# Decays projected among queries, keys and values, with beta in a bank of its own, in a decoder layer

### What does this kernel compute?

```python
q = silu(_dconv(x @ Wq, cqw, cqb))            # _dconv: causal, 4 taps
k = silu(_dconv(x @ Wk, ckw, ckb)) * DK ** (-0.5)
v = silu(_dconv(x @ Wv, cvw, cvb))
a = sigmoid(x @ Wa + ba)                      # decays
beta = sigmoid(x @ Wb + bb)

def step(S, ins):
    qt, kt, vt, at, bt = ins
    err = jnp.einsum('bhvk,bhk->bhv', S, kt) - vt
    Sn = at[..., None] * S - bt[..., None, None] * err[..., None] * kt[:, :, None, :]
    return Sn, jnp.einsum('bhvk,bhk->bhv', Sn, qt)
```

### Which lines change?

Beta goes to bank 7 and is projected after two units; its sigmoid's and the square root's tables are loaded ahead by activations whose result nobody reads. Each head's units come in the order keys, queries, values. The decay of head h is projected into bank 6 after units 2h and 2h+1, and ScalarE copies it with its bias. The sigmoid of the decays is taken in eight pieces of 64 tokens for all heads: the first at unit 18, the others in the recurrence. GpSimd works out the first chunk's decay tables after the keys of six heads. The first grams use bank 6.

```diff
+ORDER = (1, 0, 2)
+FRONT = [("unit", 0), ("unit", 1), ("beta", 0), ("decay", 0)] + [
+    item for h in range(1, H) for item in (("unit", 2 * h), ("unit", 2 * h + 1), ("decay", h))] + [
+    ("unit", u) for u in range(2 * H, 3 * H)]
+SPREADS = {3: (0,), 4: (1,)} | {3 * h + 1: (h,) for h in range(2, H)}
+DECAY_BANK, BETA_BANK, EARLY_GRAMS = 6, 7, 6
+SPAN = 2 * CH
+SIGMOID_AT, TABLES_AFTER = 18, 6
+SIGMOIDS = {0: 1, 1: 2, 5: 3, 9: 4, 13: 5, 17: 6, 21: 7}
...
@@ gpsimd
             for h in range(H):
+                if h == TABLES_AFTER:
+                    pool.wait_ge(decay_ready, 1)
+                    work_out_decays(nc.gpsimd, me, 0, 0)
+                    work_out_decays(nc.gpsimd, me, 0, 1)
                 pool.wait_ge(beta_spread_kept, h + 1)
-                pool.wait_ge(silu_ready, 3 * h + 2)
+                pool.wait_ge(silu_ready, 3 * h + 1)
...
@@ scalar
-            act.wait_ge(constants_ready, 9)
+            act.wait_ge(constants_ready, 4)
+            nc.scalar.activation(unread[:, 0:1], eps_col[:, 0:1], ACT.Sqrt)
             act.wait_ge(moments_ready, NT)
             nc.scalar.activation(std[:, 0:NT], mv[:, 0:NT, 1], ACT.Sqrt, bias=eps_col[:, 0:1]).then_inc(std_ready, 1)
+            nc.scalar.activation(unread[:, 1:2], eps_col[:, 0:1], ACT.Sigmoid)
...
+            def keep_decay(h):
+                act.wait_ge(decay_projected, h + 1)
+                nc.scalar.activation(A[:, h], PS[:, DECAY_BANK, :], ACT.Identity, bias=cw[:, h, 15:16]).then_inc(decay_copied, 1)
+
+            def decay_sigmoid(part):
+                act.wait_ge(decay_copied, H)
+                tokens = A[:, :, part * SPAN:(part + 1) * SPAN]
+                nc.scalar.activation(tokens, tokens, ACT.Sigmoid).then_inc(decay_ready, 1)
...
-            decay_units(0, 3)
+            for u in range(3 * H + 1):
+                h, q = u // 3, ORDER[u % 3]
+                if u % 2 == 0 and 0 < u <= 2 * H:
+                    keep_decay(u // 2 - 1)
+                if u == SIGMOID_AT:
+                    decay_sigmoid(0)
+                if u == 3 * H:
+                    decay_ends(0)
+                for n in SPREADS.get(u, ()):
+                    act.wait_ge(beta_spread, n + 1)
+                    nc.scalar.activation(KB[:, n // HG, :, n % HG], PS[:, BETA_BANK, :], ACT.Copy).then_inc(beta_spread_kept, 1)
+                if h < H:
+                    ...
+                if u == 1:
+                    beta_sigmoid()
+                if u >= 2:
+                    activate(u - 2)
+
             own_gram(0)
-            decay_units(3, 4)
             own_gram(1)
-            decay_units(4, 5)
+            activate(3 * H - 1)
             act.wait_ge(pickers_ready, 1)
             later_gram(0, 0)
-            decay_units(5, 6)
             later_gram(0, 1)
-            decay_units(6, H)
-            act.wait_ge(decay_ready, H)
-            decay_ends(0)
...
                 errors_turned(m)
+                if m in SIGMOIDS:
+                    decay_sigmoid(SIGMOIDS[m])
...
@@ tensor
+            for kind, u in FRONT:
+                if kind == "beta":
+                    project_beta()
+                elif kind == "decay":
+                    wait(pe, decay_copied, u)
+                    project_unit(WEIGHTED.index((kind, u)), DECAY_BANK, decay_projected)
+                else:
+                    for n in SPREADS.get(u, ()):
+                        ...
+                    wait(pe, conv_ready, u - 5)
+                    project_unit(WEIGHTED.index((kind, u)), u % 6, qkv_projected)
...
-            decay_units(0, 3)
+            pe.wait_ge(decay_copied, H)
             pe.wait_ge(beta_keys_ready, H)
-            pe.wait_ge(conv_ready, 3 * H)
-            pe.wait_ge(silu_ready, 3 * H)
+            pe.wait_ge(silu_ready, 3 * H - 1)
             own_gram(0)
             own_gram(1)
+            pe.wait_ge(pickers_ready, 1)
+            pe.wait_ge(conv_ready, 3 * H - 1)
+            dots_first(0)
             later_gram(0, 0, 2)
-            later_gram(0, 1, 2)
-            decay_units(6, H)
-            pe.wait_ge(decay_ready, H)
-            pe.wait_ge(pickers_ready, 1)
-            dots_first(0)
             dots_first(1)
             dots_second(0)
+            later_gram(0, 1, 2)
             dots_first(2)
...
@@ vector
-            dve.wait_ge(decay_ready, H)
-            me.did(nc.vector.memset(X, 0.0))
-            dve.wait_ge(decay_ones_ready, 2 * HALF)
-            work_out_decays(nc.vector, me, 0, 0)
-            work_out_decays(nc.vector, me, 0, 1)
+            me.link(nc.vector.memset(X, 0.0))
             build_dots(0)
             build_dots(1)
+            dve.wait_ge(silu_ready, 3 * H)
```

More of the change, by code:

```diff
@@ L64 @@
 BQ = 4 * QUAD
+ORDER = (1, 0, 2)
+FRONT = [("unit", 0), ("unit", 1), ("beta", 0), ("decay", 0)] + [
+    item for h in range(1, H) for item in (("unit", 2 * h), ("unit", 2 * h + 1), ("decay", h))] + [
+    ("unit", u) for u in range(2 * H, 3 * H)]
+WEIGHTED = [item for item in FRONT if item[0] != "beta"]
+SPREADS = {3: (0,), 4: (1,)} | {3 * h + 1: (h,) for h in range(2, H)}
[3 more added lines that the diff above has]
+SIGMOIDS = {0: 1, 1: 2, 5: 3, 9: 4, 13: 5, 17: 6, 21: 7}
 def wait(eng, sem, value):
@@ L127, in decoder_layer @@
         own_s = sb("own_s", [P, C])
+        unread = sb("unread", [P, 4])
         SCR = 22976
@@ L165, in decoder_layer @@
         GM = cut(2 * GN * 2 * HG * REACH).rearrange("p (u g y h t) -> p u g y h t", u=2, g=GN, y=2, h=HG)
+        at[0] = max(at[0], projections_end)
         GS = cut(2 * 2 * NP * 2 * C).rearrange("p (u y j t) -> p u y j t", u=2, y=2, j=2 * NP)
-        at[0] = max(at[0], projections_end)
         pick = cut(C * P).rearrange("p (s c) -> p s c", s=C)
@@ L315, in decoder_layer @@
         decay_projected = sem("decay_projected")
+        decay_copied = sem("decay_copied")
         decay_ready = sem("decay_ready")
@@ L436, in decoder_layer @@
         out_tiles = out.rearrange("b (i p) d -> p (b i) d", p=P)
-        A_BANKS = (6, 7, 2)
         QL = C + 2
@@ L481, in _ @@
             sp.dma_start(cw[:, :, :], conv_pack).then_inc(small_loaded, 16)
[L483 to L486, removed]
+            for at_, (kind, u) in enumerate(WEIGHTED):
+                if at_ >= RING:
+                    before, done = WEIGHTED[at_ - RING]
+                    wait(sp, qkv_projected if before == "unit" else decay_projected, done + 1)
+                sp.dma_start(wh[:, at_ % RING], w_qkva[u // 3 * 3 + ORDER[u % 3] if kind == "unit" else 3 * H + u]
+                             ).then_inc(weights_loaded[at_ % RING], 16)
             sp.dma_start(wg_early, w_gate[:, 0:2]).then_inc(gate_weights_loaded, 16)
@@ L649, in _ @@
             inverse(0)
+            pool.wait_ge(silu_ready, 3 * H)
             for m in range(NBLK):
@@ L662, in _ @@
                         wait(pool, decay_ends_kept, o)
+                        wait(pool, decay_ready, (o + 1) // 2 + 1)
                         work_out_decays(nc.gpsimd, me, o + 1, 0)
@@ L734, in _, with beta_sigmoid @@
         def _(act):
-            act.wait_ge(constants_ready, 9)
+            act.wait_ge(constants_ready, 4)
+            nc.scalar.activation(unread[:, 0:1], eps_col[:, 0:1], ACT.Sqrt)
             act.wait_ge(moments_ready, NT)
             nc.scalar.activation(std[:, 0:NT], mv[:, 0:NT, 1], ACT.Sqrt, bias=eps_col[:, 0:1]).then_inc(std_ready, 1)
+            nc.scalar.activation(unread[:, 1:2], eps_col[:, 0:1], ACT.Sigmoid)
+            act.wait_ge(constants_ready, 9)
             act.wait_ge(small_loaded, 64)
[L740 to L743, removed]
+            def beta_sigmoid():
+                act.wait_ge(beta_projected, 1)
+                nc.scalar.activation(betaT[:, :, :], PS[0:H, BETA_BANK:BETA_BANK + B, :], ACT.Sigmoid,
+                                     bias=bb_sb[:, 0:1]).then_inc(beta_sigmoid_ready, 1)
+                nc.scalar.activation(unread[:, 2:3], eps_col[:, 0:1], ACT.Silu)
+                act.wait_ge(beta_sigmoid_ready, 1)
+                nc.scalar.mul(betaT[:, :, :], betaT[:, :, :], S2).then_inc(beta_ready, 1)
+            def keep_decay(h):
[5 more added lines that the diff above has]
+                nc.scalar.activation(tokens, tokens, ACT.Sigmoid).then_inc(decay_ready, 1)
             def activate(u):
-                n, q = u // 3, u % 3
+                n, q = u // 3, ORDER[u % 3]
                 dst = (KQ[:, 1, n, 1:L + 1], KQ[:, 0, n, 0:L], VO[:, n])[q]
@@ L751, in activate @@
                 nc.scalar.activation(dst, acc[:, u % 4], ACT.Silu).then_inc(silu_ready, 1)
[L753 to L765, removed]
             def own_gram(p):
@@ L770, in own_gram @@
                 wait(act, own_gram_masked, p - 1)
-                nc.scalar.activation(raw[:, p % 2], PS[:, GRAM_BANK, 0:2 * HG * 2 * C], ACT.Copy).then_inc(own_gram_kept, 1)
+                nc.scalar.activation(raw[:, p % 2], PS[:, EARLY_GRAMS if p < 2 else GRAM_BANK, 0:2 * HG * 2 * C],
```

(66 more changed lines are left out.)

### What did one profiled run look like?

One profiled execution on the slowest core, in us unless ns is written; L12 is line 12 of the kernel. 1 busy time (PEld: TensorE's weight loads), 2 busy tenths in 40 slices (PEclk: granted clock), 3 DMA queues, 4 the chain that ended last, 5 costly groups with the idle time before them and its releaser, 6 DMA issues.

```text
span 735.5 us, 11868 instructions; the slowest of 8 cores (729.0 to 735.5 us)
## 1 busy us (share of the span) xinstructions
PE 601.2 (82%) x3684; PEld 404.9 (55%) x3688; DVE 486.7 (66%) x1377; ACT 323.9 (44%) x816; POOL 326.6 (44%) x883
## 2 busy tenths in 40 slices
PE   3999877877887887888888759785776897899997
PEld 0433457766776776777777743363553445463333
DVE  4699276888888888887888965347695155660102
ACT  1666523555445555553555414325524751621111
POOL 5022175788777777886777730050070701000000
PEclk9999978999999999999999969998689999888888
DMA  3112300000000000000000005062000002730700
GB/s 90 50 60 78 127 1 1 1 2 0 2 1 1 3 1 2 0 2 1 2 1 1 2 1 200 1 193 72 1 0 8 5 2 75 243 133 6 251 1 8
DMA packets 12638, 30.02 MB, mean 41 GB/s; under 512 B 2544, under 2 KB 9328, under 8 KB 10272
## 3 DMA queue, kind: packets, MB, share of 16 engines
q1 hardware_dynamic: 12576, 29.26, 12.2%
HBM read 29.13 MB, written 0.13 MB: 40 GB/s over the span
## 4 chain that ended last, share of the span: by engine, by line
PE 51%; DVE 29%; ACT 11%; issue 6%; POOL 2%; DMA 0%; DVEq 0%; SPq 0%; POOLq 0%; ACTq 0%
PE PS L1548 5%; PE PS L1169 5%; PE PS L1140 4%; DVE scratch L1655 4%; PE PS L1179 4%; DVE PS L1683 4%; DVE scratch L1907 3%; PE PS L1436 3%; ACT scratch L798 2%; PE PS L1527 2%; PE PS L1261 2%; PE PS L1106 2%; PE PS L1066 2%; PE PS L1151 2%; PE PS L1127 2%
## 5 line engine op out<-in xcount | busy, mean ns | idle before, releaser
L1140 PE MATMUL PS<-scratch 128*128 128x72 f32 x252 | 42.3, 292 | 35.6 <-ACT scratch L798 35.6
L1117 PE MATMUL PS<-scratch 128*128 128x128 f32 x512 | 66.1, 278 | 2.4 <-DVE scratch L1674 1.6
L1117 PEld LDWEIGHTS PS<-scratch 128*128 128x128 f32 x512 | 63.1, 194 | 4.5 <-issue 1.7
L1066 PE MATMUL PS<-xT,scratch 128*128 128x512 f32 x128 | 60.0, 615 | 4.0 <-ACT betaT L741 2.1
L1140 PEld LDWEIGHTS PS<-scratch 128*128 128x128 f32 x252 | 34.7, 200 | 49.3 <-issue 49.3
L1683 DVE TENSOR_TENSOR PS<-scratch,PS 128x96 f32<-128x96 f32 (+1 forms) x192 | 52.5, 273 | 11.8 <-POOL scratch L605 0.7
L1655 DVE SCALAR_TENSOR_TENSOR scratch<-PS,cw,scratch 128x511 f32<-128x511 f32 (+2 forms) x72 | 48.4, 741 | 13.5 <-ACT scratch L761 13.2
L1671 DVE TENSOR_TENSOR scratch<-PS,scratch 128x512 f32<-128x512 f32 x64 | 43.7, 682 | 17.8 <-issue 17.7
L798 ACT ACTIVATE scratch<-PS 128x256 f32<-128x256 f32 x63 | 24.1, 383 | 64.4 <-PE PS L1151 63.9
L1151 PE MATMUL PS<-ident,scratch 128*128 128x128 f32 x126 | 26.7, 294 | 28.7 <-DVE scratch L1735 28.7
L1066 PEld LDWEIGHTS PS<-xT,scratch 128*128 128x128 f32 x128 | 24.0, 195 | 38.1 <-issue 29.3
(11 more groups left out here) (281 smaller groups left out, 1574.9 us busy)
## 6 DMA issues: line engine op xcount, KB each, us to landing
scratch<-w_gate_up SPq DMA_DIRECT2D x10, 1024.0 KB, 9.7
scratch<-w_qkva SPq DMA_DIRECT2D x32, 128.0 KB, 2.0
kept<-w_gate_up SPq DMA_DIRECT2D x4, 1024.0 KB, 6.4
scratch<-w_down SPq DMA_DIRECT2D x10, 128.0 KB, 8.0
kept<-w_o SPq DMA_DIRECT2D x1, 1024.0 KB, 9.1
kept<-slots SPq DMA_DIRECT2D x1, 1024.0 KB, 6.4
KQ<-w_gate_up SPq DMA_DIRECT2D x1, 1024.0 KB, 6.1
VO<-w_gate_up SPq DMA_DIRECT2D x1, 1024.0 KB, 6.2
```

What stands on the lines that cost most here:

```text
L1066: ins = nc.tensor.matmul(PS[:, bank, :], wh[:, u % RING, k, :], xT[:, k, :], start=(k == 0), stop=(k == KT - 1))
L1117: ins = nc.tensor.matmul(PS[:, DOT_FIRST[m % 2], :].rearrange("p (a t s) -> p a t s", t=C, s=HALF)[:, :, :, s], pick[:, s, :], own_block[: ...
L1140: ins = nc.tensor.matmul(eff[:, :, HG * g:HG * (g + 1)], WT[:, o % 2, g], GM[:, o % 2, g, :, :, c0:c0 + C + 1], start=True, stop=True)
```

### How fast was the old version?

| what | value |
|---|---|
| median of 3 runs | 726.23 us (725.38 to 729.86) |
| profiled execution, slowest core | span 735.5 us (cores 729.0 to 735.5) |
| TensorE (PE) busy | 601.2 us, 82% |
| VectorE (DVE) busy | 486.7 us, 66% |
| ScalarE (ACT) busy | 323.9 us, 44% |
| GpSimd (POOL) busy | 326.6 us, 44% |
| L1066, projections of units | 128 matmuls, 60.0 us with the overlap of their ends, mean 615 ns |
| L1655, taps | 72, 48.4 us busy, mean 741 ns, 13.5 us idle before them |
| chain that ended last | PE 51%, DVE 29%, ACT 11% |

### What did the forecast say?

Up to 77 us TensorE and VectorE were both taken as bounds; a first solve 1.4 us earlier, against about 2 us of partly hidden sigmoid waits, netted nothing to 1 to 2 us gained: 724.5 us, range 718.5 to 730.

### Did it help?

New time over old: 1.0142, so slower.

The changed kernel takes 738.54 us (median of 4 runs, 736.52 to 740.03) against 727.22 us before: a ratio of 1.0142, 95% interval 1.0118 to 1.0167. It is 11.3 us slower.

A forecast was written before the change was run, and what follows sets the result against it.

The forecast's parts named there:

- the earlier start: At the kernel's start: without the wait for beta the first unit starts 5.68 us earlier, 12.69 instead of 18.37 us.
- the preloaded square root: At the kernel's start: preloading the square root's table saves a table load more, 1.28 us; 7.0 us with the earlier start.
- the front is bound by TensorE: Front: decays (13.7 to 14.5 us) and beta (1.8 us) fill TensorE; last unit near 80 us, last silu near 86.7.
- from the last silu to the first solve in 8.2 us: Before the recurrence: grams, dots, dots by decays and inverse take about 8.2 us; first solve near 95 us, not 96.33.
- the sigmoids in the recurrence: Recurrence: seven 0.61 us sigmoids on ScalarE delay gram copies; TensorE waits 0.3 us for most, about 2 us, partly hidden.
- 5.6 us as the worst: Recurrence: each sigmoid delays TensorE by its full length, 5.6 us less 1.4, giving 730.4 us; over 1% slower 0.06.
- the direct term: Recurrence: the later sigmoids' own delay to TensorE through the gram copies, counted as about 2 us in all.
- The rival: Theory B of the experiments: longer unbroken projections lower the clock, sigmoids cost only their own delay; no chance given.

### Why was the prediction wrong?

**The outcome.** I forecast 724.5 us with a range of 718.5 to 730, a little faster; measured were 738.5 us, 1.4% slower. The main cause is TensorE's clock on the slowest cores, which falls to half more often with the change. In the profiled execution two of eight cores are late, at 737 us against 725 to 728, and they set the time. (The recurrence is the loop of 64 blocks behind the first solve.) On such a core the recurrence alone grew from 346.9 to 360.2 us, 13.3 us. Of these 2.65 us are the delay that the later sigmoids of decays make for TensorE, 0.6 us stand in three later blocks, and the remaining 10 us go with a clock at half for 61.4 us of the recurrence instead of 42.8 (0.89 of full speed instead of 0.98 from 140 to 250 us). On a core that is not late the clock is at half for 43.4 us, about as before, and the recurrence grew by 3.4 us, little more than the 2.65 and 0.6. On the late core the first solve comes 3.3 us later as well, of which 2.9 us are the clock's too: it fell behind a stretch in which TensorE had no work. With the later sigmoids ahead of the recurrence and 5.4 us of unread projections in TensorE's gap, the recurrence took 344.1 to 348.9 us on all eight cores. The cores that stayed out of the third level of the clock, 0.81, then ended at a median of 720.3 us, against 719.2 us before and 725.7 us or more for the change: the loss is mended, and nothing is gained.

**Right: the earlier start.** I said that the wait for beta goes, 5.68 us. The first unit starts at 12.70 us instead of 18.37.

**Wrong, small: the preloaded square root.** I counted 1.28 us for the table load. It gained nothing: the normalization on VectorE started 1.78 us sooner (6.05 for 7.83 us) and ended no sooner, since its first instruction took 2.48 us instead of 0.70, beside memsets of GpSimd; the last of the same four instructions, with no memset beside it, takes 0.40 us. Core 4 of the changed kernel, VectorE and then GpSimd:

```profile
6.05 3.09 DVE L1640 TENSOR_SCALAR scratch<-kept,mv,rstd 128x256 f32<-128x256 f32 x2
```

```profile
3.67 3.50 POOL L589 MEMSET scratch<- 128x4096 f32 x1
...
7.21 1.18 POOL L591 MEMSET scratch<- 128x1280 f32 x1
8.33 0.66 POOL L592 MEMSET scratch<- 128x512 f32 x1
```

The first instruction ends at 8.53 us, just after the 1280-column memset, in both kernels and on 15 of their 16 cores, whether it starts at 5.89 or at 7.94 us. No run moved the memsets, so this is read from the trace and not tested. The Trainium skill (SBUF — State Buffer, "SBUF: two separate sides") has a pair of ports that VectorE, in its two-port modes, shares with GpSimd, and that one of them locks for a whole instruction. The trace agrees in that the instruction ends only behind a memset; it got no turn between three memsets that followed each other.

**Nearly right: the front is bound by TensorE.** I put the last projection near 80 us and the silu of the last queries near 86.7 us; they ended at 82.4 and 88.5 us. The decays among the units give back the 5.7 us of the early start and more: the last unit is projected 12 us later than before (70.1 us).

**Wrong: from the last silu to the first solve in 8.2 us.** This step failed, for I took the dots at the speed they had before, where the decay projections stood between the grams. With the decays gone TensorE was idle for 6.3 us, its clock fell to 1.2 GHz at 84 to 87 us, and from the first gram to the first solve it took 10.9 us. With the gap filled by unread projections the clock stayed up and it took 8.0 us on all eight cores, both with 10.5 us of them and the later sigmoids in the recurrence, and with 5.4 us of them and the sigmoids ahead of it; so 2.9 us are the clock's. The first solve came at 99.6 us and not at 95; the other 1.8 us are the silu's.

**Wrong by the term that decided: the sigmoids in the recurrence.** I counted about 2 us, 0.3 us a block, and 5.6 us as the worst. At full clock they cost 0.44 us in six blocks, 2.65 us, so the direct term was nearly right. What I left out of the term is TensorE's clock: between 140 and 250 us it fell to half seven times on a late core, twice on most others, and once on the same core before. With these pieces of ScalarE taken out of the recurrence, the delay and the additional falls went together, on all eight cores. With a copy behind each piece, which made it twice as long, all eight cores had six or seven falls there; the recurrence took 364 us or more on each, 14 us more than on a core that was not late, but only 4 us more than on a late one. So the pieces bring the falls on, and more delay makes more cores late, not a late core much later.

That the falls come by way of TensorE's longer wait in such a block, 0.71 us for the gram copy where it is 0.20 us without the sigmoid, is argued and not shown: no run gave TensorE the wait without the piece on ScalarE. The Trainium skill (TensorE: Matmul & The Clock Gate, "What's actually happening") has the clock set by how busy the engine has been lately, released by activity and halved when it is idle. The traces agree in the front, where the clock fell behind 6.3 us of idle time and not when these were filled; in the recurrence it fell with TensorE busy for 89.00 of 110 us, so there the agreement is in the direction alone.

The rival, that the longer unbroken stretch of projections brings the falls on, is refuted: the same stretch stood in the kernel without the later sigmoids, which had no additional falls, and more projections behind it kept the clock up.

**What stays open.** Why some cores get the additional falls and others do not is not explained: cores of the same kernel and chip ended at 725 or at 737 us, and their first solves lay within 1.6 us. The traces show by what they can be told apart. On the 16 cores of the changed kernel's two profiled executions, the six with seven falls are those whose clock first fell at 85.8 to 86.3 us; where it fell at 84.0 to 85.0 us there were two (nine cores), and where it fell at 86.8 us five (one core, which ended at 727.6 us). Nor is the third level of the clock, 0.81, which cost some 12 us or more on some cores of each kernel, tied to the change. The profiled execution before had it on all cores, on cores 4 to 7 only after the recurrence, so the 11.3 us between the medians are not split exactly. At the end of the recurrence a core that is not late is 6.0 us behind core 4 of the kernel before, a late one 16.5 us.

### What carries over to other kernels?

Before moving work away from a place where it seems to be in the way, ask whether it keeps TensorE busy there: here the decay projections between the grams did, and without them the next matmuls ran at half speed. A small piece put into a tight loop on another engine is to be priced by the wait it makes for TensorE and by the clock that it may cost: here 10 us beside 2.65 us on the late cores, and next to nothing on the others. With eight cores, compare core by core and by stage: the slowest core's time mixed the change with a clock level, 0.81, that came with and without it.

### What did the runs show of the hardware?

Unread matmuls can pay: 5.4 us of them in an idle stretch kept the clock at 2.4 GHz, and what had taken 10.9 us behind it took 8.0. TensorE need not stand still for its clock to fall: from 140 to 250 us it was busy for 88 to 90 of 110 us on the cores shown here, and the clock fell once to seven times. VectorE's earlier start can be worth nothing beside GpSimd memsets: 2.48 us for an instruction that took 0.40 us without them. The clock has a third level, 0.81, that came on a whole die, on four cores of eight in two dies, or on two cores alone.
